# Raw transposes of ctx and x, a rank-one centring term in the scores, one table load, and a new VectorE order in a gated cross-attention and 4-bit FFN kernel

## What was changed

ctx and x are turned as they are loaded, two tiles to a PSUM bank, and one half of each is copied by ScalarE and the other by VectorE. The centring of ctx enters the scores as a product of two rows (x's means, ctx's negated sums), turned by TensorE and copied by VectorE. ctx_c is formed by ScalarE, scaled by D, and the gate's tanh divided by D in turn. Three table loads become one. The scale parts are made in two portions. VectorE's order changes: the group steps and one-hots come after the scores' maximum, the down one-hots between weights 3 and 4, x2's sum behind weight 7, the sums' copy behind weights 8 and 9, the statistics behind weight 11, the unpacking of words2 behind weight 13; the zero part of chunk 0 moves from behind job 10 to behind job 12. Warm-up products go from 18 and 4 to 13.

```diff
-WARM_UP, WARM_BETWEEN = 18, 4
+WARM_UP = 13
...
     ctx_order_in = dram("ctx_order_in", [P, D], F32)
-    consts_in = dram("consts_in", [P, C_COLS], F32)
-    scales_in = dram("scales_in", [P, S_COLS], F32)
...
-    ints_in = dram("ints_in", [P, I_COLS], I32)
+    tables_in = dram("tables_in", [P, C_COLS + I_COLS + S_COLS], I32)
...
         x_order, ctx_order = sb("x_order", [P, D], F32), sb("ctx_order", [P, D], F32)
         x_c = sb("x_c", [P, D], F32)
-        consts, ints = sb("consts", [P, C_COLS], F32), sb("ints", [P, I_COLS], I32)
-        scale_parts = sb("scale_parts", [P, PARTS, S_COLS], F32)
+        tables = sb("tables", [P, C_COLS + I_COLS + PARTS * S_COLS], I32)
+        consts, ints = tables[:, 0:C_COLS].bitcast(F32), tables[:, C_COLS:C_COLS + I_COLS]
+        scale_parts = tables[:, C_COLS + I_COLS:C_COLS + I_COLS + PARTS * S_COLS].bitcast(F32).rearrange("p (c n) -> p c n", c=PARTS)
+        rows = sb("rows", [1, 2 * P], F32)
         zero_parts = sb("zero_parts", [P, PARTS, Z_COLS], F32)
         z4 = sb("z4", [P, Z_COLS], I32)
...
-        half_pow, veps1, rstd1, score_scale, neg_max, exp_bias, exp_sum, exp_inv, veps2, rstd2, tanh_scale, h_scale, neg_mean = (
-            small[:, n:n + 1] for n in range(13))
+        half_pow, veps1, _, score_scale, neg_max, exp_bias, exp_sum, exp_inv, veps2, rstd2, tanh_scale, h_scale, neg_mean, ctx_sum, tanh_x = (
+            small[:, n:n + 1] for n in range(15))
...
-        xT_ps, ctxT_ps, score_ps, x2_ps = psum[:, 0], psum[:, 1], psum[:, 2, 0:P], psum[:, 3]
+        score_ps, x2_ps = psum[:, 2, 0:P], psum[:, 3]
+        xT_ps, ctxT_ps = ([psum[:, bank, 0:2 * P] for bank in banks] for banks in ((0, 4), (1, 3)))
+        rows_ps = psum[0:1, 5, 0:2 * P]
         x2T_ps = [psum[:, half, 0:2 * P] for half in range(2)]
...
         def _(sp):
             sp.dma_start(ctx_order[:, :], ctx_order_in).then_inc(ctx_order_loaded, 16)
             sp.dma_start(x_order[:, :], x_order_in).then_inc(x_order_loaded, 16)
-            sp.dma_start(consts[:, :], consts_in).then_inc(consts_loaded, 16)
-            sp.dma_start(ints[:, :], ints_in).then_inc(ints_loaded, 16)
-            sp.dma_start(scale_parts[:, 0, :], scales_in).then_inc(scales_loaded, 16)
+            sp.dma_start(tables[:, 0:C_COLS + I_COLS + S_COLS], tables_in).then_inc(tables_loaded, 16)
             for c in range(3):
                 sp.dma_start(words[c][:, :, :], words_in[c]).then_inc(words_loaded[c], 16)
...
             pool.memset(zeros_to_turn[:, :, :, :], 0.0).then_inc(turn_cleared, 1)
...
-            pool.wait_ge(moments_made, 2)
-            pool.tensor_scalar(veps1, moments[:, 1, 1:2], EPS, None, ALU.add).then_inc(pool_ln1, 1)
+            pool.wait_ge(moments_made, 1)
+            pool.tensor_scalar(veps1, moments[:, 1, 1:2], EPS, float(P), ALU.add, ALU.mult).then_inc(pool_ln1, 1)
             pool.wait_ge(pool_ln1, 1)
             pool.wait_ge(half_pow_made, 1)
-            pool.tensor_tensor(rstd1, veps1, half_pow, ALU.pow).then_inc(pool_ln1, 1)
-            pool.wait_ge(pool_ln1, 2)
-            pool.tensor_scalar(score_scale, rstd1, float(P) ** -0.5, None, ALU.mult).then_inc(pool_ln1, 1)
+            pool.tensor_tensor(score_scale, veps1, half_pow, ALU.pow).then_inc(pool_ln1, 1)
...
                                  high_half3(scale_parts[:, :, at:at + SHORT_BLOCKS * GI]).rearrange("p c (u g) -> p u c g", g=GI)).then_inc(scales_placed, 1)
             pool.tensor_copy(to_turn[:, 0, :, :].rearrange("p b (j r) -> p (b j) r", j=GROUPS)[:, :, 0:PARTS * GI].rearrange("p u (c g) -> p u c g", c=PARTS),
...
-            pool.tensor_copy(to_turn[:, 2, :, :].rearrange("p b (j r) -> p (b j) r", j=GROUPS)[:, :, 0:PARTS * GD].rearrange("p u (c g) -> p u c g", c=PARTS),
-                             high_half3(scale_parts[:, :, GU_COLS:S_COLS]).rearrange("p c (u g) -> p u c g", g=GD)).then_inc(down_scales_placed, 1)
...
             pool.wait_ge(hot_made, 1)
             pool.tensor_copy(w_gu[0][:, 0, :, SHORT:SHORT + 2 * GI].rearrange("p t (m g) -> p t m g", m=2), hot_gu[:, :, :, 0:GI]).then_inc(hot_sum_made, 1)
...
+            pool.wait_ge(tanhs_made, 1)
+            pool.tensor_scalar(tanh_x, tanhs[:, 0:1], 1.0 / D, None, ALU.mult).then_inc(tanh_x_made, 1)
+
+            pool.wait_ge(probs_made, 1)
             pool.wait_ge(z_unpacked, 1)
             pool.tensor_scalar(z_float[:, :], z4[:, :], 1.0 - CENTRE, -1.0, ALU.add, ALU.mult).then_inc(zero_step, 1)
             pool.wait_ge(zero_step, 1)
             for n in range(2):
                 pool.wait_ge(zero_step, n + 3)
                 pool.tensor_tensor(zero_parts[:, n + 1, :], zero_parts[:, n, :], high_half(zero_parts[:, n, :]), ALU.subtract).then_inc(zero_step, 1)
+
+            pool.wait_ge(parts_made, 4)
+            pool.tensor_copy(to_turn[:, 2, :, :].rearrange("p b (j r) -> p (b j) r", j=GROUPS)[:, :, 0:PARTS * GD].rearrange("p u (c g) -> p u c g", c=PARTS),
+                             high_half3(scale_parts[:, :, GU_COLS:S_COLS]).rearrange("p c (u g) -> p u c g", g=GD)).then_inc(down_scales_placed, 1)
...
             pool.wait_ge(zero_step, 5)
...
                                   consts[:, C_ROW_D:C_ROW_D + ROWS].unsqueeze(1).broadcast_to([P, PICKS, ROWS]),
                                   ALU.is_equal).then_inc(hot_down_made, 1)
...
-            def scale_part(n):
-
-                if n == 1:
-                    dve.wait_ge(scales_loaded, 16)
-                else:
-                    dve.wait_ge(parts_made, n - 1)
-                source = scale_parts[:, n - 1, :]
-                dve.tensor_tensor(scale_parts[:, n, :], source, high_half(source), ALU.subtract).then_inc(parts_made, 1)
+            def scale_part(n, first, last):
+
+                if first == 0 and n == 1:
+                    dve.wait_ge(tables_loaded, 16)
+                if n == 2:
+                    dve.wait_ge(parts_made, 1 if first == 0 else 3)
+                source = scale_parts[:, n - 1, first:last]
+                dve.tensor_tensor(scale_parts[:, n, first:last], source, high_half(source), ALU.subtract).then_inc(parts_made, 1)
...
             def unpack(tile, loaded, shift=I_SHIFT):
...
             dve.memset(warm[:, :], 0.0).then_inc(warm_made, 1)
...
             dve.wait_ge(ctx_order_loaded, 16)
-            ln_stats(0, ctx_order[:, :])
-            dve.wait_ge(moments_made, 1)
-            dve.tensor_scalar(ctx_c[:, :], ctx_order[:, :], moments[:, 0, 0:1], None, ALU.subtract).then_inc(ctx_centred, 1)
+            dve.tensor_reduce(ctx_sum, ctx_order[:, :], AX_X, ALU.add, negate=True).then_inc(stats_made, 1)
+            dve.wait_ge(ctx_turned, 2)
+            dve.tensor_copy(ctxT[:, 2:4, :], ctxT_ps[1].rearrange("p (t m) -> p t m", t=2)).then_inc(ctxT_copied, 1)
             dve.wait_ge(x_order_loaded, 16)
             dve.bn_stats(stats[:, 1, :], x_order[:, :]).then_inc(stats_made, 1)
-            group_step(0)
             dve.wait_ge(stats_made, 2)
             dve.bn_aggr(moments[:, 1, :], stats[:, 1, :]).then_inc(moments_made, 1)
+            dve.wait_ge(x_turned, 2)
+            dve.tensor_copy(xT[:, 2:4, :], xT_ps[1].rearrange("p (t m) -> p t m", t=2)).then_inc(xT_copied, 1)
+            dve.wait_ge(moments_made, 1)
+            dve.tensor_scalar(neg_mean, moments[:, 1, 0:1], -1.0, None, ALU.mult).then_inc(neg_mean_made, 1)
+            dve.wait_ge(rows_turned, 1)
+            dve.tensor_copy(rows[:, :], rows_ps).then_inc(rows_copied, 1)
+            group_step(0)
+
+            dve.wait_ge(scored, 1)
+            dve.tensor_reduce(neg_max, score_ps, AX_X, ALU.max, negate=True).then_inc(max_made, 1)
+            scale_part(1, 0, GU_COLS)
+            dve.wait_ge(max_made, 1)
+            dve.wait_ge(pool_ln1, 2)
+            dve.tensor_tensor(exp_bias, neg_max, score_scale, ALU.mult).then_inc(bias_made, 1)
             group_step(1)
-            dve.wait_ge(moments_made, 2)
-            dve.tensor_scalar(neg_mean, moments[:, 1, 0:1], -1.0, None, ALU.mult).then_inc(neg_mean_made, 1)
+            scale_part(2, 0, GU_COLS)
             group_step(2)
             one_hots()
-            scale_part(1)
-
-            dve.wait_ge(scored, 1)
-            dve.tensor_reduce(neg_max, score_ps, AX_X, ALU.max, negate=True).then_inc(max_made, 1)
-            dve.wait_ge(max_made, 1)
-            dve.wait_ge(pool_ln1, 3)
-            dve.tensor_tensor(exp_bias, neg_max, score_scale, ALU.mult).then_inc(bias_made, 1)
-            scale_part(2)
-            unpack_zeros()
             dve.wait_ge(exp_made, 1)
             dve.reciprocal(exp_inv, exp_sum).then_inc(inv_made, 1)
             dve.wait_ge(inv_made, 1)
-            dve.wait_ge(tanhs_made, 1)
-            dve.tensor_scalar(probs[:, :], probs[:, :], exp_inv, tanhs[:, 0:1], ALU.mult, ALU.mult).then_inc(probs_made, 1)
+            dve.wait_ge(tanh_x_made, 1)
+            dve.tensor_scalar(probs[:, :], probs[:, :], exp_inv, tanh_x, ALU.mult, ALU.mult).then_inc(probs_made, 1)
+            unpack_zeros()
```

(93 more changed lines are left out.)

## What the kernel has to compute

```python
def xattn(ctx, q):                      # key = value = ctx, per batch (128 x 512)
    sim = einsum('ncs,nds->ncd', ctx, q) * 128 ** -0.5
    return einsum('ncd,nds->ncs', softmax(sim, axis=1), ctx)   # axis 1: over the rows of ctx
def dequant(qw, s, z, g_idx):           # 4 bits, groups through g_idx
    return s[g_idx] * (nibbles(qw) - (nibbles(z) + 1)[g_idx])
x = x + tanh(g_xattn) * xattn(ctx, layernorm(x))
h = silu(layernorm(x) @ Wg) * (layernorm(x) @ Wu)    # 512 -> 1376
x = x + tanh(g_ffn) * (h @ Wd)                       # 1376 -> 512
```

## Baseline

| | before |
|---|---|
| device time, median of 3 | 58.24 us |
| profiled execution: its own time / span of the slowest core | 58.25 us / 56.7 us (cores 55.7 to 56.7) |
| busy: PE, PEld, DVE, ACT, POOL | 50.0 (88%), 28.8, 34.3 (60%), 23.6 (42%), 26.0 us |
| chain that ended last, by engine | PE 82%, DVE 7%, issue 3%, ACT 2% |
| PE busy from 15 to 20, 20 to 25, 25 to 30, 30 to 40 us | 5.00, 4.12, 5.00, 10.00 us |
| granted TensorE clock | 1.00 in every stretch and on every core |
| warm-up products (PE, L718), 22, one of them | 371 ns the shortest, 417 ns median and longest |
| DVE weight tile L427, 128x352, four | 1.80 us at 14.18 and 1.81 us at 16.82 |
| DVE weight tile L427, 128x512, two | 1.27 us at 22.64 |
| DVE unpacking L405 of words1 and words2, 128x1024 each | 1.53 us for both at 19.44 |
| DVE x2 L532, statistics L357 and L359 | 1.09, 0.69 and 0.18 us |

### Profiler output for the unedited kernel

How to read it: one execution, slowest core, us unless ns; L and a number is a source line. 1 busy time by engine, 2 the same in 40 slices (tenths; PEclk the granted TensorE clock), 3 DMA queues, 4 the chain that set the end, 5 groups by cost and what they waited for, 6 DMA issues and landing times.

```text
span 56.7 us, 993 instructions; the slowest of 8 cores (55.7 to 56.7 us)
## 1 busy us (share of the span) xinstructions
PE 50.0 (88%) x235; PEld 28.8 (51%) x235; DVE 34.3 (60%) x70; ACT 23.6 (42%) x45; POOL 26.0 (46%) x53
## 2 busy tenths in 40 slices
PE   0899958959999997599999999999999999999900
PEld 0677847747446562242242423423638888766500
DVE  1007960788999978994549796989914700052330
ACT  1900335476006199097959999600307021000000
POOL 2891071197793186947995893998000000000000
PEclk9999999999999999999999999999999999999999
DMA  0399699999100000000000000000000000000022
GB/s 0 69 312 157 83 322 328 315 309 335 64 12 0 0 0 6 0 0 0 6 0 0 0 0 0 0 0 0 0 12 0 0 0 0 0 0 0 0 92 92
DMA packets 1589, 3.56 MB, mean 63 GB/s; under 512 B 304, under 2 KB 816, under 8 KB 1456
## 3 DMA queue, kind: packets, MB, share of 16 engines
q1 hardware_dynamic: 1440, 3.38, 21.4%
q10 hardware_dynamic: 144, 0.13, 0.6%
HBM read 3.24 MB, written 0.26 MB: 62 GB/s over the span
## 4 chain that ended last, share of the span: by engine, by line
PE 82%; DVE 7%; issue 3%; ACT 2%; DVEq 0%; ACTq 0%
PE psum L698 30%; PE psum L743 18%; PE psum L718 9%; PE psum L693 4%; PE psum L672 4%; PE psum L725 2%; DVE w_gu L427 2%; PE psum L788 2%; PE psum L805 2%; PE psum L810 2%; PE psum L668 2%; PE psum L712 2%; PE psum L777 2%; DVE probs L523 1%; PE psum L782 1%
## 5 line engine op out<-in xcount | busy, mean ns | idle before, releaser
L698 PE MATMUL psum<-w_gu,x2T 128*128 128x512 f32 (+1 forms) x40 | 19.2, 589 | 0.0
L743 PE MATMUL psum<-w_down,hiddenT 128*128 128x256 f32 (+1 forms) x44 | 10.5, 387 | 0.0
L344 POOL TENSOR_TENSOR w_gu<-late_words,w_gu 128x512 f32<-128x512 bf16 x8 | 9.1, 1163 | 2.4 <-ACT late_words L591 2.3
L427 DVE SCALAR_TENSOR_TENSOR w_gu<-words,psum 128x352 f32<-128x352 uint8 (+1 forms) x16 | 8.8, 598 | 2.1 <-PE psum L672 2.1
L698 PEld LDWEIGHTS psum<-w_gu,x2T 128*128 128x128 f32 x40 | 6.8, 189 | 6.0 <-issue 5.3
L743 PEld LDWEIGHTS psum<-w_down,hiddenT 128*128 128x128 f32 x44 | 8.0, 189 | 1.3
L718 PE MATMUL psum<-warm 128*128 128x256 bf16 x22 | 5.1, 415 | 1.6 <-DVE warm L494 1.6
L581 ACT ACTIVATE w_gu<-psum 128x512 f32<-128x512 f32 x8 | 4.3, 596 | 2.2 <-PE psum L672 2.2
L344 POOL TENSOR_TENSOR w_down<-late_words,w_down 128x512 f32<-128x512 bf16 x4 | 4.4, 1129 | 0.9 <-ACT late_words L591 0.9
L427 DVE SCALAR_TENSOR_TENSOR w_down<-down_words,psum 128x512 f32<-128x512 uint8 x7 | 4.4, 683 | 0.5 <-PE psum L668 0.5
L591 ACT ACTIVATE late_words<-words 128x512 bf16<-128x512 uint8 x8 | 4.6, 636 | 0.0
(11 more groups left out here) (107 smaller groups left out, 67.0 us busy)
## 6 DMA issues: line engine op xcount, KB each, us to landing
words<-words_in SPq DMA_DIRECT2D x2, 512.0 KB, 8.1
down_words<-down_in SPq DMA_DIRECT2D x1, 1024.0 KB, 10.9
words<-words_in SPq DMA_DIRECT2D x1, 352.0 KB, 6.4
ctx_order<-ctx_order_in SPq DMA_DIRECT2D x1, 256.0 KB, 3.3
x_order<-x_order_in SPq DMA_DIRECT2D x1, 256.0 KB, 3.4
out<-y SPq DMA_DIRECT2D x1, 128.0 KB, 1.7
out<-y ACTq DMA_DIRECT2D x1, 128.0 KB, 1.8
scale_parts<-scales_in SPq DMA_DIRECT2D x1, 124.0 KB, 4.7
```

Source lines behind the costliest of these rows:

```text
L344: pool.tensor_tensor(tile, late_words[:, n, :], tile, ALU.mult).then_inc(late_formed, 1)
L427: dve.scalar_tensor_tensor(out=tile, in0=source.bitcast(U8).rearrange("p (n t) -> p n t", t=4)[:, :, byte], scalar=-CENTRE, in1=scale, op0 ...
L698: pe.matmul(psum[:, acc_bank(c, gu), 0:WIDTH[c]], x2T[:, t, :], w_gu[c][:, gu, t, 0:WIDTH[c]], start=(t == 0), stop=False)
L743: mm = pe.matmul(down_ps[half], hiddenT[:, i, :], w_down[:, i, columns], start=(i == 0), stop=(i == DT - 1), skip_group_check=True)
```

## Forecast, written ahead of the run

The head was taken to set the time until 24 us, then an almost unbroken TensorE. A loss of 3.95 us less 0.15 gained gave 62.0 us; with 0.9 for slower products the forecast was 62.9, range 61.1 to 65.2.

## Measured

Run time went up by 16.8%.

The changed kernel takes 68.11 us (median of 4 runs, 67.27 to 68.33); the kernel before took 58.17 us in the same runs. The ratio is 1.168, with a 95% interval of 1.155 to 1.180. A median takes in every execution; a ratio leaves out those that are over 1.5% above the quickest of their kernel or in which one die is over 1% longer than the other at a lower clock.

What follows compares the result with a forecast made beforehand.

Steps and rivals of the forecast that it cites:

- The stall: Before gathers 18 and 19: ScalarE's copies wait behind late words for words2's unpack; job 10 at 30.2 instead of 26.25, costing 3.95 us.
- The head: Up to the product with probs: scores end about 1 us earlier, one-hots later; start 12.45 instead of 12.60, gaining 0.15 us.
- The failed step: TensorE after its pauses: slower products, 0.9 us added to 62.0 to reach the forecast of 62.9 us.
- the sum of 62.0: Whole kernel: 3.95 us lost before job 10 less 0.15 gained before the product with probs, 3.8 us more, giving 62.0 us.
- The fewer warm-up products: TensorE's start: named with pauses around the scores, beside a hint of a slower array early on; no separate size given.
- The other side: First long projections: ScalarE's copies not held back, weight 8 earlier, saving 1.2 us of TensorE's idle time; 57.0 us; faster 0.06.
- The earlier weight 8: Around 22 to 24 us: would save 1.2 us of TensorE's idle time if ScalarE's copies were not held back.
- The recorded 417 ns of a warm-up product: TensorE's first products: median 417 ns, quickest 371, at a full clock reading, where modelled ends hint at a slower array early on.

## Review

### Why the prediction was wrong: two slow stretches of TensorE, priced at about a fifth of their size

The change made the kernel 9.9 us slower, 58.2 to 68.1. Main cause: VectorE's new order left TensorE idle twice, and with each hole its granted clock fell to 0.50. The one-hots, moved behind the scores' maximum, made it wait 1.9 us before it could turn them; the unpacking of words2, moved behind weight 13, made it wait 4.2 us before gathers 18 and 19. With the one-hots alone put back the kernel took 65.0 us, with the unpacking alone 61.9, with both 59.2, and with 18 warm-up products instead of 13 besides, 58.2.

- Direction: slower was forecast, and it was slower, but the forecast of 62.9 us and its range up to 65.2 miss 68.1.
- The stall. It was said that ScalarE could copy the next scales only behind late words that wait for the unpacking of words2, and that job 10 would start at 30.2 us instead of 26.25. The mechanism holds. With the head's hole filled by products of zeros, the seven of eight cores that came to their scores at the fast pace started job 10 at 30.3 to 30.9 us. The wait itself was 4.2 us where over 5 were named, and with the unpack alone put back the kernel took 61.9 us.
- The head. It was said that scores 1 us earlier would gain almost nothing, as the one-hots now came last, and that the product with probs would start at 12.45 us instead of 12.60. With the clock held up it started at 12.3 to 13.0 us on those seven cores, where the kernel before had 11.6 to 12.6: the order was read rightly, but the head loses about 0.5 us instead of gaining 0.15. In the changed kernel it started at 14.16 on the slowest core, since there everything from the one-hots on ran at half clock.
- The failed step. The forecast of 62.9 us has 0.9 us on top of the sum of 62.0, the author's estimate for slower products after TensorE's pauses; no row and no run shows this figure. What the runs showed in its place are two stretches at a granted clock of 0.50 on every core of the changed kernel, about 4.3 us on the slowest. The first: job 0 of core 4 starts at 17.80 us in the changed kernel and, on the same core with the hole filled, at 15.45, so 2.35 us (1.1 to 2.7 us on the six others that came to their scores at the fast pace). The second: 32.4 us from job 10 to the end instead of the 30.45 that the kernel before and the one with the stall filled needed, 1.95 us. The times agree: filling the holes, one at a time and with no other change, brought the time from 68.1 to 66.0 and to 65.9 us.
- The miss of 5.2 us in terms: 3.4 are the slow stretches beyond the 0.9 of the forecast. Another 0.9 are job 10's start with the clock up, 30.93 us on that core, 4.7 us behind the 26.25 of before where 3.8 were forecast. The last 0.8 is that the profiled execution, from which these numbers are, took 67.27 us and the median is 68.11. In each of the other three executions the slowest core spans 66.5 to 66.8 us at a mean clock that reads 0.94 to 0.97, higher than the 0.89 of the slowest core in the profiled one. That is what a core slow from its start looks like (with words2 early, core 6: 60.0 us at 1.00, the seven others 57.9 to 59.5 at 0.93 to 0.97), so this 0.8 us is likely the cut in warm-up products; these executions have no trace, and it is not shown.
- How it could have been priced: x's centred product took 1.16 us before; at the granted clock of 0.50 it took 2.08. Everything on TensorE from the one-hots to job 0 was on the path, so each microsecond of it cost nearly another one (0.92 us for those 1.16) while the clock was low. On the slowest core the clock was low from 10 to 17 us (granted 0.50 to 0.55).
- The fewer warm-up products (13 instead of 18 and 4) were named only beside the pauses. They cost 0.5 to 1.0 us by themselves once the rest was mended (59.2 us with 13, of which the quickest execution took 58.3, and 58.2 with 18). With 13, one core of eight ran its scores at 421 ns each in three of six profiled executions; in the one with 18 all ran them at 275.
- The other side, that the copies were not held back and the time would be 57.0 us, did not occur. The earlier weight 8 is real (with both moves undone and 18 warm-up products job 8 starts at 23.69 us instead of 24.01) but brings nothing at the end: 58.20 us against 58.24. Of the 0.32 us, all are left at job 10 (25.93 against 26.25); the gathers behind job 11 then take 0.57 us instead of 0.40, and 0.14 are left at the last product (53.57 against 53.71).

The recorded 417 ns of a warm-up product were indeed a slow pace, at a granted clock that read 1.00: the kernel before took 4.00 us for the 18 at its start, 0.22 each, and the 16 of the same size that filled the head's hole took 1.92 us, 0.12 each, 272 ns each in the median (core 0). And in three of six profiled executions with 13 warm-up products one core of eight came to its scores still at 421 ns a product, and in the one with 18 none did.

### What to carry to other kernels

An instruction moved back on one engine must be followed through the queues of the others: here an unpack that fed only late tiles held up, through ScalarE's order, gathers that had nothing to do with it. Price holes like these two in TensorE's work (1.9 and 4.2 us) twice, as idle time and as the products behind them at a granted clock of 0.50, here another 2.35 and 1.95 us. Where such a hole can't be closed, try products of zeros in it: here they took the second price away (68.1 us to 66.0 and to 65.9). Look at warm-up on the slowest core by its durations, since one core of eight sets the time.

### What the runs showed of the hardware that was not expected

- With a wait of 1.9 us the granted clock fell from 1.00 to 0.50 on all eight cores of the changed kernel, between 9 and 12.5 us, behind a head in which TensorE had already paused for 0.2 to 1.0 us and with 13 warm-up products; the same wait behind 18 was not measured. It stayed low for 3 to 7 us, most of them with TensorE busy again.
- The fall can come after the wait: on core 3 of the changed kernel TensorE works again from 10.82 us, x's centred product at 11.16 still takes 1.16 us, and only from about 12.3 us is the clock at 0.50 (the product with probs, 2.02 us at 12.88).
- The fall may not come every time. With the unpack of words2 alone put back, three of the 48 core spans of six executions are 56.4 to 56.5 us at a mean clock of 1.00, where no core with a lower mean clock was below 57.6; these three have no trace.
- Products of zeros held the clock up: with 16 of them in the head the granted clock read 1.00 on all eight cores up to 26 us, with 70 in the stall it read 1.00 on all eight from 18 to 50 us.
- The clock column can read 1.00 on a core whose array is slow. In three of the six profiled executions with 13 warm-up products one core of eight had scores of 421 ns instead of 275 at a reading of 1.00; where no change is recorded, the durations tell. The kernel before shows it in its first products, 417 ns each in the median at a reading of 1.00, where the same product in the filled head took 272:

```profile
1.60 4.00 PE L718 MATMUL psum<-warm 128*128 128x256 bf16 x18 [1.60 <-DVE warm L494]
```
